# Gated cross-attention block: batch 1's front in float32r parts, Wq and Wk on SyncE's queue, new instruction orders

### What is the reference?

```python
def _L0_xattn_ref(teacher_logits, teacher_features, Wq, bq, Wk, bk):
    query = jnp.einsum('bnc,dc->bnd', teacher_features, Wq) + bq
    key = jnp.einsum('bnc,dc->bnd', teacher_features, Wk) + bk
    energy = jnp.einsum('bnd,bmd->bnm', query, key)
    attention = jax.nn.softmax(energy, axis=-1)
    return jnp.einsum('bln,bmn->blm', teacher_logits, attention)

# _L0_ffn_ref: out = (x @ weight) * scale, then rows rescaled by
# tanh(norm) / norm and clipped to a norm of 0.99
x = x + jnp.tanh(g_xattn[0]) * _L0_xattn_ref(_layernorm(x), ctx_1024, Wq, bq, Wk, bk)
x = x + jnp.tanh(g_ffn[0]) * _L0_ffn_ref(_layernorm(x), weight, scale)
```

### What was edited?

`FULL` goes from 2 to 1, so that batch 1's context and its query and key are split into float32r parts like those of batches 2 and 3, in the same buffers. Wq and Wk move to SyncE's queue, behind the first context. The scratch tiles get memory of their own. The lists of all five engines are in a new order, with the semaphore counts to match.

The core of the diff, with the openings of the lists (SyncE, ScalarE, VectorE) and TensorE's list to the end of its front; the rest of the lists moves calls in the same manner, and adds or removes none but those of batch 1's front:

```diff
-    FULL = 2
+    FULL = 1
...
-        squares = wqk_full[:, :].bitcast(BF16).rearrange("p (h n) -> p h n", h=2)
+        squares = sbuf("squares", [P, 2, N], BF16)
...
-        x_junk = wqk_rows[:, :].bitcast(BF16).rearrange("p (h n) -> p h n", h=2)
+        x_junk = sbuf("x_junk", [P, 2, N], BF16)
...
+            def load_wqk(i):
+                sp.dma_start(wqk_rows[:, i * C:(i + 1) * C], (wq, wk)[i]).then_inc(wqk_in, 16)
+
...
             load_ctx(0)
+            load_wqk(0)
+            load_wqk(1)
             load_x(0, 0)
             load_x(0, 1)
             load_x(0, 2)
             load_x(0, 3)
             load_ctx(1)
+            load_weights()
             load_ctx(2)
-            load_weights()
             turn_x(0, 0)
             turn_x(0, 1)
             load_x(1, 0)
             load_x(1, 1)
+            load_x(1, 2)
...
-                if n == 0:
-                    act.wait_ge(w_turned, 1)
...
-            act.dma_start(wqk_rows[:, 0:C], wq).then_inc(wqk_in, 16)
-            act.dma_start(wqk_rows[:, C:2 * C], wk).then_inc(wqk_in, 16)
...
@@ -566,134 +566,136 @@
             weights_qk_hi()
             x_hi(0, 0)
             copy_q(0, 0)
+            turn_hi(1, 0)
+            turn_hi(1, 1)
             x_hi(0, 1)
-            copy_ct(1, 0)
             gate_tanh()
-            x_hi(0, 2)
             exp(0, 0)
             exp(0, 1)
             row_factor(0, 0)
             p_hi(0, 0)
+            project_hi(1, 0)
+            exp(0, 2)
+            project_hi(1, 1)
             row_factor(0, 1)
-            exp(0, 2)
+            row_factor(0, 2)
             p_hi(0, 1)
+            p_hi(0, 2)
+            exp(0, 3)
             turn_hi(2, 0)
-            row_factor(0, 2)
-            exp(0, 3)
-            copy_q(1, 0)
-            p_hi(0, 2)
+            x_hi(0, 2)
             row_factor(0, 3)
+            p_hi(0, 3)
             turn_hi(2, 1)
-            p_hi(0, 3)
+            exp(1, 0)
             sum_x(1, 0)
...
@@ -863,193 +865,195 @@
             moments_x(0, 0)
             copy_ct2(0, 1)
             stats_x(0, 1)
+            moments_x(0, 1)
             stats_x(0, 2)
-            moments_x(0, 1)
             moments_x(0, 2)
+            weights_qk_lo()
             stats_x(0, 3)
             x_lo(0, 0)
-            weights_qk_lo()
+            copy_k(0, 1)
+            turn_lo(1, 0)
+            row_max(0, 0)
+            turn_lo(1, 1)
+            row_max(0, 1)
+            row_inv(0, 0)
             moments_x(0, 3)
-            copy_k(0, 1)
             x_lo(0, 1)
-            copy_ct2(1, 1)
-            row_max(0, 0)
-            row_max(0, 1)
-            x_lo(0, 2)
-            row_inv(0, 0)
             row_max(0, 2)
             row_inv(0, 1)
+            p_lo(0, 0)
+            project_lo(1, 0)
+            row_inv(0, 2)
             row_max(0, 3)
-            p_lo(0, 0)
-            row_inv(0, 2)
+            project_lo(1, 1)
             p_lo(0, 1)
+            p_lo(0, 2)
+            row_inv(0, 3)
+            row_max(1, 0)
...
@@ -1074,7 +1078,7 @@
                 if j == 0:
                     pe.wait_ge(ctx_in[b], 16)
                 if b == 2:
-                    pe.wait_ge((ct_full_done, ct2_full_done)[j], 2)
+                    pe.wait_ge(ct_lo_done, j + 1)
                 if b == 3:
                     pe.wait_ge(exp_done, T * 2 + 3 + j)
                 for t in range(T):
@@ -1090,7 +1094,7 @@
                     pe.wait_ge(ct_lo_done, CT * (b - FULL + 1))
                     pe.wait_ge(wqk_lo_done, 1)
                 if b == 2:
-                    pe.wait_ge((q_full_done, k_full_done)[i], 2)
+                    pe.wait_ge(qk_lo_done, i + 1)
                 for j in range(CT):
                     c = slice((i * CT + j) * P, (i * CT + j + 1) * P)
                     if b < FULL:
@@ -1127,7 +1131,7 @@
                     for m in range(T):
                         pe.wait_ge(pt_in[m], 16 * (b + 1))
                 if n < 2:
-                    pe.wait_ge(ct_lo_done, CT * 1)
+                    pe.wait_ge(ct_lo_done, CT * 2)
                 else:
                     pe.wait_ge(y_done, n - 1)
                 lhs, rhs = xt[b % 2], pt[b % 2]
@@ -1170,7 +1174,7 @@
 
             def turn_weights_max():
                 pe.wait_ge(w_spread_done, 1)
-                pe.wait_ge(qk_lo_done, 2)
+                pe.wait_ge(qk_lo_done, 4)
                 pe.transpose(w_max_bank[:, 0:P], w_max_row[:, :], ident[:, :]).then_inc(w_max_turned, 1)
 
             pe.wait_ge(warm_done, 1)
@@ -1187,61 +1191,61 @@
             energy(0, 0)
             energy(0, 1)
             energy(0, 2)
+            project(1, 0)
+            project(1, 1)
             energy(0, 3)
             turn_ctx(2, 0)
-            project(1, 0)
-            project(1, 1)
             turn_ctx(2, 1)
             energy(1, 0)
             energy(1, 1)
             energy(1, 2)
+            energy(1, 3)
             project(2, 0)
             project(2, 1)
-            energy(1, 3)
             attend(0, 0)
             attend(0, 1)
-            turn_weights_max()
+            attend(0, 2)
             energy(2, 0)
             energy(2, 1)
+            turn_weights_max()
+            attend(0, 3)
             energy(2, 2)
-            attend(0, 2)
-            attend(0, 3)
...
```

More of the change, by code:

```diff
@@ L226, in _ @@
             turn_p(1, 3)
+            load_x(2, 3)
+            turn_x(1, 1)
+            turn_x(1, 2)
+            turn_z(0, 0)
+            turn_x(1, 3)
             load_ctx(3)
-            turn_x(1, 1)
             load_x(3, 0)
+            turn_z(0, 1)
             load_x(3, 1)
-            turn_z(0, 0)
-            turn_z(0, 1)
+            turn_z(0, 2)
+            turn_x(2, 0)
             load_x(3, 2)
-            turn_x(1, 2)
+            turn_x(2, 1)
+            turn_z(0, 3)
+            load_x(3, 3)
             turn_p(2, 0)
-            turn_x(1, 3)
+            turn_z(1, 0)
             turn_p(2, 1)
-            turn_z(0, 2)
-            turn_z(0, 3)
-            turn_x(2, 0)
             turn_p(2, 2)
             turn_p(2, 3)
+            turn_z(1, 1)
             store(0, 0)
-            turn_x(2, 1)
-            load_x(3, 3)
-            turn_z(1, 0)
+            turn_x(2, 2)
+            turn_z(1, 2)
             store(0, 1)
-            turn_z(1, 1)
-            turn_x(2, 2)
+            turn_z(1, 3)
+            turn_x(2, 3)
             store(0, 2)
-            turn_x(2, 3)
-            turn_z(1, 2)
             turn_p(3, 0)
-            turn_z(1, 3)
+            store(0, 3)
             turn_x(3, 0)
+            turn_z(2, 0)
             turn_p(3, 1)
+            turn_z(2, 1)
             turn_p(3, 2)
             turn_p(3, 3)
-            store(0, 3)
-            turn_z(2, 0)
+            turn_x(3, 1)
             store(1, 0)
+            turn_x(3, 2)
             store(1, 1)
-            turn_x(3, 1)
-            turn_x(3, 2)
-            turn_z(2, 1)
+            turn_x(3, 3)
             store(1, 2)
+            turn_z(2, 2)
             store(1, 3)
-            turn_z(2, 2)
             turn_z(2, 3)
-            turn_x(3, 3)
+            turn_z(3, 0)
             store(2, 0)
-            turn_z(3, 0)
             turn_z(3, 1)
@@ L361, in _ @@
             rstd_x(0, 2)
+            rstd_x(0, 3)
             norm_x(0, 2)
-            rstd_x(0, 3)
+            norm_x(0, 3)
             scale_weights(0)
@@ L368, in _ @@
             mean_x(1, 0)
-            mean_x(1, 1)
-            norm_x(0, 3)
             rstd_x(1, 0)
             norm_x(1, 0)
+            mean_x(1, 1)
             rstd_x(1, 1)
+            mean_x(1, 2)
             norm_x(1, 1)
-            mean_x(1, 2)
+            rstd_x(1, 2)
             mean_x(1, 3)
-            rstd_x(1, 2)
+            norm_x(1, 2)
             rstd_y(0, 0)
+            norm_z(0, 0)
             mean_x(2, 0)
-            norm_z(0, 0)
             mean_x(2, 1)
             rstd_x(1, 3)
-            norm_x(1, 2)
             norm_x(1, 3)
             rstd_y(0, 1)
+            rstd_x(2, 0)
             norm_z(0, 1)
-            rstd_x(2, 0)
-            mean_x(2, 2)
             norm_x(2, 0)
             rstd_x(2, 1)
+            mean_x(2, 2)
             rstd_y(0, 2)
             norm_z(0, 2)
+            norm_x(2, 1)
             rstd_y(0, 3)
+            norm_z(0, 3)
             mean_x(2, 3)
-            norm_z(0, 3)
+            rstd_y(1, 0)
+            norm_z(1, 0)
             norm_o(0, 0)
-            norm_x(2, 1)
-            rstd_y(1, 0)
             rstd_x(2, 2)
-            norm_z(1, 0)
+            norm_x(2, 2)
+            rstd_y(1, 1)
             mean_x(3, 0)
-            rstd_y(1, 1)
-            norm_x(2, 2)
+            rstd_x(2, 3)
             norm_z(1, 1)
-            rstd_x(2, 3)
-            mean_x(3, 1)
+            rstd_y(1, 2)
             norm_x(2, 3)
             norm_o(0, 1)
-            rstd_y(1, 2)
+            mean_x(3, 1)
+            rstd_x(3, 0)
             norm_z(1, 2)
```

(315 more changed lines are left out.)

61 lines of the change are left out of this document (21 added, 40 removed).

### What does the profiler show before the change?

The page is one execution under the profiler, slowest core; times in us unless marked ns, Lnnn a source line. Parts: engine busy times, 40 slices in busy tenths (PEclk is TensorE's granted clock), DMA queues, the critical chain, the costliest instruction groups (busy, mean ns, idle before and its releaser), DMA issues.

```text
span 128.2 us, 1986 instructions
## 1 busy us (share of the span) xinstructions
PE 118.5 (92%) x517; PEld 57.9 (45%) x517; DVE 103.3 (81%) x241; ACT 82.5 (64%) x206; POOL 79.4 (62%) x149
## 2 busy tenths in 40 slices
PE   6989998999999889999999999999999999999920
PEld 2444453564644445745544444444444444445400
DVE  0069889999999967997999799779999487491962
ACT  0453799899999958969968959917444323423330
POOL 2056879562059762689899789988876566215110
PEclk9999999999999999999999999999999999999995
DMA  2989999799999985898898969998996845772062
GB/s 55 337 235 376 337 229 228 155 211 167 278 229 208 242 245 88 124 199 167 152 212 213 236 151 196 130 240 203 278 175 202 154 92 128 151 215 84 16 229 82
DMA packets 58042, 24.51 MB, mean 191 GB/s; under 512 B 50864, under 2 KB 53424, under 8 KB 58032
## 3 DMA queue, kind: packets, MB, share of 16 engines
q1 hardware_dynamic: 57024, 23.99, 83.8%
q10 hardware_dynamic: 1008, 0.40, 1.4%
HBM read 7.87 MB, written 4.19 MB: 94 GB/s over the span
## 4 chain that ended last, share of the span: by engine, by line
PE 58%; DVE 14%; DMA 4%; ACT 4%; SPq 3%; issue 2%; POOL 1%; POOLq 0%; DVEq 0%
PE ffn_ps L1065 10%; PE ffn_ps L1067 10%; PE ffn_ps L1066 10%; PE pv_ps L1065 8%; PE pv_ps L1066 7%; PE pv_ps L1067 7%; DVE p_parts L746 5%; DMA xt<-x_parts 4%; SPq L181 3%; DVE neg_max L738 2%; DVE w_max L830 2%; ACT probs L475 2%; PE front_ps L1067 1%; PE front_ps L1065 1%; PE front_ps L1066 1%
## 5 line engine op out<-in xcount | busy, mean ns | idle before, releaser
L1065 PE MATMUL pv_ps<-pt,xt 128*128 128x512 f16 x64 | 24.3, 379 | 1.3 <-DMA pt<-p_parts 0.7
L1066 PE MATMUL pv_ps<-pt,xt 128*128 128x512 f16 x64 | 24.3, 379 | 0.0
L1067 PE MATMUL pv_ps<-pt,xt 128*128 128x512 f16 x64 | 24.3, 379 | 0.0
L1065 PE MATMUL ffn_ps<-w_hi,zt 128*128 128x512 f16 x60 | 22.8, 379 | 0.0
L1066 PE MATMUL ffn_ps<-w_hi,zt 128*128 128x512 f16 x60 | 22.7, 379 | 0.0
L1067 PE MATMUL ffn_ps<-w_lo,zt 128*128 128x512 f16 x60 | 22.7, 379 | 0.0
L527 ACT ACTIVATE wqk_full<-ffn_ps,f_unit 128x512 bf16<-128x512 f32 x15 | 10.2, 681 | 11.8 <-PE ffn_ps L1067 11.8
L520 ACT ACTIVATE z_parts<-zn 128x512 f16<-128x512 f32 x15 | 9.4, 626 | 12.9 <-POOL zn L342 12.9
L318 POOL TENSOR_SCALAR xn<-x_rows,x_nm,x_rstd 128x512 f32<-128x512 f32 x16 | 13.8, 861 | 4.6 <-DVE x_parts L759 3.9
L342 POOL TENSOR_SCALAR zn<-y_rows,y_nm,y_rstd 128x512 f32<-128x512 f32 x16 | 15.3, 954 | 1.7 <-issue 1.5
L785 DVE TENSOR_TENSOR z_parts<-zn,z_parts 128x512 f16<-128x512 f32 x15 | 11.1, 748 | 3.5 <-ACT z_parts L520 3.3
(11 more groups left out here) (130 smaller groups left out, 233.6 us busy)
## 6 DMA issues: line engine op xcount, KB each, us to landing
x_rows<-in_x SPq DMA_DIRECT2D x16, 256.0 KB, 4.8
out<-y_rows SPq DMA_DIRECT2D x15, 256.0 KB, 2.3
ctx_rows<-in_ctx SPq DMA_DIRECT2D x4, 512.0 KB, 6.7
ws_rows<-in_L_ffn_weight SPq DMA_DIRECT2D x1, 1024.0 KB, 11.5
scale_all<-in_L_ffn_scale SPq DMA_DIRECT2D x1, 256.0 KB, 11.6
xt<-x_parts SPq DMA_TRANSPOSE x16, 3.7
pt<-p_parts SPq DMA_TRANSPOSE x16, 3.2
zt<-z_parts SPq DMA_TRANSPOSE x15, 3.2
```

What stands on the lines that cost most here:

```text
L1065: pe.matmul(dst, lhs_hi, rhs_hi, start=start, stop=False)
L1066: pe.matmul(dst, lhs_lo, rhs_hi, start=False, stop=False)
L1067: return pe.matmul(dst, lhs_hi, rhs_lo, start=False, stop=stop)
```

### How fast was the old version?

| | |
|---|---|
| time, median of 3 | 130.44 us (130.33 to 130.87) |
| the profiled execution's own time | 130.24 us |
| its span in the profile | 128.2 us |
| TensorE matmul busy | 118.5 us, 92% |
| VectorE busy | 103.3 us, 81% |
| ScalarE busy | 82.5 us, 64% |
| GpSimd busy | 79.4 us, 62% |
| mean granted TensorE clock | 0.988 |

### What did the forecast say?

TensorE was taken to bound the kernel. Products -1.4, new waits +1.0, transposes -0.6 and start -0.2 summed to -1.2 us, giving 129.3 us, range 127.5 to 131.3 us.

### Faster or slower?

The kernel now needs 6.5% more time.

The changed kernel took 139.07 us (median; 138.6 to 139.97) beside 130.66 us for the kernel before: a ratio of 1.0648, 95% interval 1.0573 to 1.0723. The profiled execution took 139.53 us and its span is 137.5 us, 9.3 us above that of the kernel before. Ratios go by the fast executions alone; the medians 137.33 and 135.57 us further down each include one slow execution.

What follows compares the result with a forecast made beforehand.

Steps and rivals of the forecast that it cites:

- the start of the kernel: At the kernel's start: the first context no longer shares its start with Wq and Wk, worth perhaps 0.2 us saved.
- the new waits in the front: Ahead of batch 1's energies and batch 2's projection: new TensorE waits, together about 1 us; first attention hardly earlier.
- The products: Batch 1's four projection products and four energies on TensorE: float32r instead of float32 saves 8 x 0.17 = 1.4 us.
- The waits at the transposes: Mid-kernel TensorE waits: turning batch 1's x tiles earlier may give back most of 1.3 us; -0.6 us in the sum.
- The strongest way to the other side: Four rests in batch 1's VectorE chain delay batch 0's last probabilities about 2.5 us, TensorE idles before first attention: about 131.5 us.

### Why was the prediction wrong?

The forecast was 129.3 us, faster; the kernel took 139.07 us beside 130.66. Two steps of the sum failed most: the start of the kernel, put at -0.2 us, and the new waits in the front, put at +1.0 us. Each is shown to cost time alone. On the kernel before, moving the loads of Wq and Wk to SyncE's queue and nothing else cost 2.3% (134.78 us, ratio 1.0229, 1.0189 to 1.0270). The float32r front with the new orders, with Wq and Wk left on ScalarE's queue, cost 2.2% (134.32 us, 1.0219, 1.0195 to 1.0244); the front and the orders were not run apart. Together they cost 6.5%. What is left above their sum depends on the yardstick: 2% against the 131.50 us that the kernel before took beside these two runs, 0.6 us against the 130.66 us that it took beside the changed kernel. It isn't assigned; in the changed kernel's profile Wk landed about 1 us later than in that of the loads alone, and why it varies so is open.

**The start: expected -0.2 us, measured +4.6.** This step failed in its sign. It reasoned that the first context would no longer share its start with Wq and Wk. The context did land a little earlier (4.4 us from its issue instead of 4.8), but the step left out what else the move does: the four loads of 128 elements of 4 bytes (biases and gates), which stood behind Wq and Wk on ScalarE's queue, became the first on it. From 5 to 7 us SyncE's queue, which now carried Wq, Wk and x, moved 111 packets and 0.11 MB where it had moved 278 and 0.51. Wk landed at 8.6 us, the first x tile at 9.6 instead of 6.5, and VectorE's copy of the context, for which the first projection waits, stood in its list behind that tile's statistics. With only the small loads issued later, Wk landed by 6.0 us on the same queue, the first energy of batch 0 came at 13.52 us, nearly as before the change (13.26; the changed kernel 17.89), and the time fell to 135.58 us (ratio to the kernel before 1.0304, where the changed kernel has 1.0648). So the early small loads cause the late start. How they do it isn't shown. In the kernel before ScalarE's queue moved 279 packets, most of them small, in the same 2 us in which SyncE's moved 278, and SyncE's queue wasn't slowed. The Trainium skill, "DMA: Bandwidth & Descriptors", section "Queues, rings and completion order", says that each DMA engine goes round the queues for which it has work and drains a whole packet of one before it turns to the next. The near-equal counts (278 and 279 before, 111 and 143 after) fit such turns, if the packets counted here are the ones meant there. The turns alone don't say why both queues together moved only 254 packets in these 2 us; that stays open.

**The clock was not in the sum.** TensorE idled 2.31 us ahead of the transposes of Wq and Wk, and the first projection then took 5.76 us instead of 3.67, at a granted clock of 0.50 from 9 to 15 us, the lower of its two levels (1.2 and 2.4 GHz). With filler matmuls in the gap, and the loads as late, it began no earlier (11.39 us; 11.20 in the changed kernel) but took 3.60 us at 1.00, and the first energy came 2.0 us earlier, so about 2.0 of the 4.6 us lost at the start are the clock. Behind the wait of 3.5 us ahead of batch 2's projection it fell again: most of that projection's matmuls stand 0.43 us apart instead of 0.23, and it took 36.75 - 32.32 = 4.4 us, where the kernel before took 27.22 - 24.09 = 3.1.

**The products: expected -1.4 us, measured -0.7.** Mis-sized. Batch 1's projection and energies took 2.94 + 2.88 = 5.8 us, where the float32 ones took 3.43 + 2.25 + 0.86 = 6.5. The first float32r matmul of each group costs up to 0.40 us instead of 0.23, and three of the four float32 energies had cost 0.75 us, not 0.86.

**The new waits of the front: expected +1 us, measured +4.1 and the clock.** The places were right: waits ahead of batch 1's energies (0.60 us) and of batch 2's projection (3.48 us). The size was not. The second wait is for batch 2's context rest, the part that rounding to float32r leaves over and that VectorE computes. The step counted two added copies on VectorE; it didn't count what lies in VectorE's list between them and what slows it. The tempting reading of the trace is that the context rest is too far back in the list. It is not the cause: with the split of batch 2 moved forward (and Wq and Wk on ScalarE's queue), TensorE waited 4.0 us for the transposed probabilities instead, the first attention came at 31.20 us where it was at 31.76, and the time was no shorter (135.57 us beside 134.32). What bounds this stretch is VectorE's whole chain up to batch 0's last probability rest (the second float16 part of its softmax rows): attention needs that part transposed, and it began 3.5 us after that rest both in this run and in the kernel before. With Wq and Wk on ScalarE's queue the last rest ended at 27.1 us instead of 24.6, 2.5 us later. Two things make up about these 2.5 us. The two added copies on VectorE cost about 0.7 us each. And GpSimd's scaling of the feed-forward weights (5.89 us) slows the probability rests: in the kernel before it ran over them as well, but the four rests of batch 0 took 0.77, 1.15, 1.64 and 0.74 us, 4.3 in all, while under the new orders, with Wq and Wk on ScalarE's queue, they took 1.17, 3.48 for the pair, and 0.73, 5.4 in all. With the scaling nearly left out the pair took 1.40 us, the wait fell to 1.4 us, and the time from 134.32 to 132.00 us (ratios to the kernel before 1.0219 and 1.0077). So the scaling is worth about 2 us in this stretch, of which the change brought about 1.1 us. The new order of VectorE's list adds nothing on balance: two of batch 1's row maxima (0.67 us each) moved ahead of the last rest, and two operations of about the same length moved behind it. That makes 2.5 of the 3.7 us by which the first attention was late with a repaired start (31.76 us instead of 28.08). The rest, the lower clock behind the wait among it, was not taken apart. The Trainium skill, "Advanced Engine Details and Errata", section "Mode Summary", says that VectorE's second memory port is shared with GpSimd, and that GpSimd's instructions and VectorE's two-port ones block each other. The two durations of the pair (3.48 and 1.40 us) agree that GpSimd's work slows this operation; that the port is the way it does so, or that the operation used both ports, no run here shows.

**The waits at the transposes: expected -0.6 us.** The reasoning spoke of most of 1.3 us, while the sum took 0.6. The waits went (none of the 0.7 and 0.6 us is left), but behind a first attention that is 8.7 us late they bought nothing: the stretch from there to the end is 0.6 us longer, with 1.3 us of new waits of TensorE for output banks that VectorE frees late.

**The strongest way to the other side** named VectorE's chain in front of the first attention: the last probabilities of batch 0 late by 2.5 us, and 131.5 us in all. With a repaired start they were late by just these 2.5 us. But the reason that it gave, the rests added to batch 1's chain, makes only the 1.4 us of the two added copies; that the other 1.1 us, which came from GpSimd, filled it up is luck. And the first attention was 3.7 us late, not 2.5, so the time was 134.32 us. It missed the start, which is half of the loss in the changed kernel's span (4.6 of 9.3 us).

### What carries over to other kernels?

When a load moves to another queue, ask also what then comes first on the queue that it left: here four loads of 512 bytes, no longer held back, cost more than the 256 KB that moved (issued later, they took the ratio from 1.0648 to 1.0304, with the 256 KB still on the new queue). On a chain that is nearly full (VectorE was busy 10.55 of 11 us), count not only the added operations but what runs on the engines beside them at their new time; and move a wait in a trial before taking the instruction it names for the cause. Gaps of 2.3 and 3.5 us on TensorE were paid twice here, the second time in the clock of what followed, and filler matmuls in the first gap gave that part back.

### What did the runs show of the hardware?

Two loads of 128 KB on SyncE's queue had landed by 6.0 us, or only at 7.6 and 8.6 us, depending on whether four 512-byte loads were issued late or first on the other queue. A probability rest on VectorE took 0.7 us with GpSimd's multiplication of two tensors nearly left out; beside it a pair took 3.48 us under the new order, and single ones took 0.77, 1.15 and 1.64 us in the kernel before. TensorE's clock fell after a gap of 2.31 us (granted clock 0.50 from 9 to 15 us, projection 5.76 us instead of 3.67) and didn't with the gap filled (1.00, 3.60 us).
